# Causal masks of an attention loop: one product over 128 rows of the array, or two over 64 rows

**Trace summary.** The page is one execution under the profiler, slowest core; times in us unless marked ns, Lnnn a source line. Parts: engine busy times, 40 slices in busy tenths (PEclk is TensorE's granted clock), DMA queues, the critical chain, the costliest instruction groups (busy, mean ns, idle before and its releaser), DMA issues.

```text
span 854.3 us, 14654 instructions
## 1 busy us (share of the span) xinstructions
PE 705.5 (83%) x5097; PEld 359.5 (42%) x5097; DVE 638.5 (75%) x1395; ACT 450.4 (53%) x922; POOL 197.2 (23%) x195
## 2 busy tenths in 40 slices
PE   4428788797987999979899899999886899899980
PEld 1116323231232234423444344445333456799880
DVE  7534899899898998997777878577643496888724
ACT  4110324360763877725175377687875356287751
POOL 7900000000000000007231040311101057367670
PEclk9655768695896999977699699799978799599996
DMA  6998310100101010000132031211202301144435
GB/s 154 154 215 161 80 45 1 45 1 11 33 7 53 2 54 3 3 1 2 40 79 60 25 77 39 58 45 33 57 2 99 99 31 49 57 60 69 61 32 151
DMA packets 58810, 47.98 MB, mean 56 GB/s; under 512 B 5745, under 2 KB 52465, under 8 KB 58257
## 3 DMA queue, kind: packets, MB, share of 16 engines
q1 hardware_dynamic: 47986, 37.31, 17.8%
q0 software_dynamic: 10752, 9.73, 7.7%
HBM read 27.89 MB, written 18.94 MB: 55 GB/s over the span
## 4 chain that ended last, share of the span: by engine, by line
PE 50%; DVE 22%; DMA 10%; ACT 6%; issue 6%; POOL 4%; SPq 2%; ACTq 0%; POOLq 0%; DVEq 0%
PE bank L1614 15%; PE bank L1599 12%; DVE part_max L1152 8%; PE bank L1580 5%; DMA acc_d<-arena,add_to 5%; ACT arena L961 3%; DMA k_d<-arena 3%; PE bank L1541 2%; PE bank L1531 2%; PE bank L1603 2%; POOL in_segment L856 2%; PE bank L1584 2%; PE bank L1713 1%; POOL acc_d L893 1%; PE bank L1565 1%
## 5 line engine op out<-in xcount | busy, mean ns | idle before, releaser
L961 ACT ACTIVATE arena<-bank 128x512 f32<-128x512 f32 (+3 forms) x640 | 295.7, 538 | 213.0 <-PE bank L1599 161.8
L1152 DVE TENSOR_REDUCE part_max<-bank 128x1 f32<-128x512 f32 (+3 forms) x640 | 353.6, 604 | 62.8 <-PE bank L1580 35.5
L1580 PE MATMUL bank<-k_stack,q_stack 60*128 60x512 bf16 (+3 forms) x640 | 201.3, 408 | 57.7 <-DVE part_max L1152 37.0
L1599 PE MATMUL bank<-q_stack,k_stack 60*128 60x512 bf16 (+3 forms) x640 | 170.2, 377 | 15.4 <-ACT arena L961 9.9
L1614 PE MATMUL bank<-arena,v_aug 128*32 128x512 f32 (+3 forms) x1280 | 157.1, 564 | 0.6
L1599 PEld LDWEIGHTS bank<-q_stack,k_stack 60*128 60x128 bf16 x640 | 44.9, 95 | 170.6 <-ACT arena L961 149.1
L1580 PEld LDWEIGHTS bank<-k_stack,q_stack 60*128 60x128 bf16 x640 | 53.4, 97 | 121.1 <-DVE part_max L1152 91.3
L856 POOL DMA_INDIRECT in_segment<-cand_at_d,row_of x16 | 15.3, 954 | 306.2 <-DVE segment_of L1244 301.7
L1584 PE MATMUL bank<-hide_q,ident_b 64*128 64x128 bf16 x512 | 70.9, 242 | 0.0
L893 POOL DMA_INDIRECT acc_d<-arena,add_to x39 | 60.7, 1556 | 36.8 <-ACT arena L1041 29.3
L873 POOL DMA_INDIRECT sums_d<-arena,token_of x16 | 25.5, 1592 | 149.4 <-DVE arena L1259 133.4
(11 more groups left out here) (262 smaller groups left out, 827.7 us busy)
## 6 DMA issues: line engine op xcount, KB each, us to landing
arena<-in_fc_dram SPq DMA_DIRECT2D x32, 256.0 KB, 2.8
q_stack<-q_d SPq DMA_DIRECT2D x8, 384.0 KB, 7.5
rows_d<-arena SPq DMA_DIRECT2D x3, 890.5 KB, 6.8
lay1b<-rows_d SPq DMA_DIRECT2D x13, 205.5 KB, 2.8
acc_d<-zeros SPq DMA_DIRECT2D x2, 1088.0 KB, 5.3
q_stack<-in_w_dram SPq DMA_DIRECT2D x1, 2048.0 KB, 9.2
arena<-acc_d SPq DMA_DIRECT2D x8, 256.0 KB, 4.9
q_d<-arena SPq DMA_DIRECT2D x4, 384.0 KB, 8.2
```

Of the source, the lines that this page charges most:

```text
L961: act.activation(probsT[:, n % NP, lo:QC], bank[2 + n % 3][:, lo:QC], ACT.Exp).then_inc(probsT_ready, 1)
L1152: dve.reduce_max(part_max[:, k % 3, j % 2 * (G // 2) + j // 2, a, kc:kc + 1], bank[MAX_BANKS[n % 3]][:, 0:w], AX.X).then_inc(max_read, 1)
L1580: mm = pe.matmul(bank[MAX_BANKS[n % 3]][:, 0:w], q_stack[rows, c, slot, P * a:P * (a + 1)], k_stack[rows, g, QC * kc:QC * kc + w], start=T ...
L1599: mm = pe.matmul(bank[2 + n % 3][:, lo:QC], k_stack[rows, g, P * kt:P * (kt + 1)], q_stack[rows, c, slot, lo:QC], start=True, stop=True)
```

**Starting point.**

| | before |
|---|---|
| median of three runs | 861.05 us |
| the three runs | 853.79, 862.04, 861.05 us |
| profiled execution | 856.12 us, span 854.3 us |
| mean granted TensorE clock | 0.835 of full speed |
| PE busy | 705.5 us (83%) |
| DVE busy | 638.5 us (75%) |
| ACT busy | 450.4 us (53%) |
| POOL busy | 197.2 us (23%) |
| mask products, max side (L1584) | 512, 70.9 us busy |
| mask products, exp side (L1603) | 512, 53.7 us busy |

**Task.**

```python
q = (qkv @ Wq + bq).reshape(B, S, H, dh).transpose(0, 2, 1, 3)
k = (qkv @ Wk + bk).reshape(B, S, KVH, dh).transpose(0, 2, 1, 3)
v = (qkv @ Wv + bv).reshape(B, S, KVH, dh).transpose(0, 2, 1, 3)
qg = q.reshape(B, KVH, G, S, dh)
scores = jnp.einsum('bhgqd,bhkd->bhgqk', qg, k) * scale
rel = jnp.arange(S)[None, :] - jnp.arange(S)[:, None]
bias = slopes.reshape(KVH, G, 1, 1) * rel
bias = jnp.where(causal, bias, -jnp.inf)
attn = jax.nn.softmax(scores + bias[None], axis=-1)
out = jnp.einsum('bhgqk,bhkd->bhgqd', attn, v)
```

**Change tried.** The mask constants lose their dimension of two, and the mask of a unit becomes one product over all 128 rows. It was two products over the 64 rows of the head's half, each of which brought half of the identity's rows. The product reads the same bank and columns. The cost model charges the mask as a step of the whole array that begins when both halves are free, so the computed order of the loop may differ. GpSimd builds the constants with three selections in place of nine.

```diff
@@ Engines.run @@
-            done = self.on_half(j % 2, start, STREAM * width + (2 * STREAM * P + 0.03 if diagonal else 0.01))
+            done = self.on_half(j % 2, start, STREAM * width + 0.01)
+            if diagonal:
+                done = self.on_array(max(self.half), STREAM * P + 0.03)
@@ constants @@
-        ident_b = sb("ident_b", [P, 2, P], BF16)
-        hide_q = sb("hide_q", [P, 2, P], BF16)
-        hide_k = sb("hide_k", [P, 2, P], BF16)
+        ident_b = sb("ident_b", [P, P], BF16)
+        hide_q = sb("hide_q", [P, P], BF16)
+        hide_k = sb("hide_k", [P, P], BF16)
@@ GpSimd, building them @@
-                    for at, turn, base in ((slice(0, P), 0, 0), (slice(0, HALF), 1, HALF), (slice(HALF, P), 1, 0)):
-                        for out, op, fill, step in ((ident_b, ALU.not_equal, 1.0, -1), (hide_q, ALU.is_ge, HIDDEN, -1),
-                                                    (hide_k, ALU.is_ge, HIDDEN, 1)):
...
-                    pool.engine_nop().then_inc(consts_ready, 1)
+                    for out, op, fill, step in ((ident_b, ALU.not_equal, 1.0, -1), (hide_q, ALU.is_ge, HIDDEN, -1),
+                                                (hide_k, ALU.is_ge, HIDDEN, 1)):
+                        last = pool.affine_select(out=out[:, :], in_=out[:, :], compare_op=op, fill=fill, base=0,
+                                                  pattern=[[step, P]], channel_multiplier=-step)
+                    last.then_inc(consts_ready, 1)
@@ TensorE, max unit @@
                     if diagonal:
-                        for u in range(2):
-                            mm = pe.matmul(bank[MAX_BANKS[n % 3]][:, w - P:w], ident_b[mask_rows, u, :],
-                                           hide_q[mask_rows, u, :], start=False, stop=True, skip_group_check=True)
+                        mm = pe.matmul(bank[MAX_BANKS[n % 3]][:, w - P:w], ident_b[:, :], hide_q[:, :],
+                                       start=False, stop=True, skip_group_check=True)
@@ TensorE, exp unit @@
                     if diagonal:
-                        for u in range(2):
-                            mm = pe.matmul(bank[2 + n % 3][:, lo:lo + P], ident_b[mask_rows, u, :],
-                                           hide_k[mask_rows, u, :], start=False, stop=True, skip_group_check=True)
+                        mm = pe.matmul(bank[2 + n % 3][:, lo:lo + P], ident_b[:, :], hide_k[:, :],
+                                       start=False, stop=True, skip_group_check=True)
```

More of the change, by code:

```diff
@@ L792, in _ @@
                 elif n == 1:
-                    pool.memset(ident_b[:, :, :], 0.0)
-                    pool.memset(hide_q[:, :, :], 0.0)
-                    link(pool.memset(hide_k[:, :, :], 0.0))
-                    for at, turn, base in ((slice(0, P), 0, 0), (slice(0, HALF), 1, HALF), (slice(HALF, P), 1, 0)):
-                        for out, op, fill, step in ((ident_b, ALU.not_equal, 1.0, -1), (hide_q, ALU.is_ge, HIDDEN, -1),
-                                                    (hide_k, ALU.is_ge, HIDDEN, 1)):
-                            last = pool.affine_select(out=out[at, turn, :], in_=out[at, turn, :], compare_op=op, fill=fill,
-                                                      base=-step * base, pattern=[[step, P]], channel_multiplier=-step)
-                        link(last)
-                    pool.engine_nop().then_inc(consts_ready, 1)
+                    pool.memset(ident_b[:, :], 0.0)
+                    pool.memset(hide_q[:, :], 0.0)
+                    link(pool.memset(hide_k[:, :], 0.0))
+                    for out, op, fill, step in ((ident_b, ALU.not_equal, 1.0, -1), (hide_q, ALU.is_ge, HIDDEN, -1),
[3 more added lines that the diff above has]
+                    last.then_inc(consts_ready, 1)
             pool.wait_ge(const_rows_out, 16)
@@ L1578, in _ @@
                         pe.wait_ge(max_read, n - 2)
-                    rows, mask_rows = slice(lo, lo + KROWS), slice(lo, lo + HALF)
+                    rows = slice(lo, lo + KROWS)
                     mm = pe.matmul(bank[MAX_BANKS[n % 3]][:, 0:w], q_stack[rows, c, slot, P * a:P * (a + 1)],
@@ L1592, in _ @@
                     rows = slice(HALF * (j % 2), HALF * (j % 2) + KROWS)
-                    mask_rows = slice(HALF * (j % 2), HALF * (j % 2 + 1))
                     if kt == 0 and j == 0:
```

**Outcome.** Change in run time: +10.9%.

| | before | after |
|---|---|---|
| median | 859.93 us (4 runs) | 958.93 us (4 runs) |
| range | 853.79 to 862.04 us | 948.70 to 964.47 us |
| ratio to before | | 1.1093, 95% interval 1.1022 to 1.1164 |
| mask products on TensorE | 1024 of 64 rows | 512 of 128 rows |
| mean granted TensorE clock of the profiled run | 0.835 | 0.797 |

The change makes the kernel 10.9% slower, about 94 us by the ratio.

What follows compares the result with a forecast made beforehand. No single engine bounds the attention loop. Lost overlap of 26 us less 10 us for lone units, plus 8 us for changes, made 24 us of TensorE, halved to about 12 us: 872 us, range 852 to 896.

Steps and rivals of the forecast that it cites:

- the changes between half and whole array: TensorE in the attention loop: some 256 switches between half and whole array at 0.03 us, an estimated 8 us more.
- The share of the chain: Attention loop: TensorE holds half of the chain, so 24 us of added TensorE time become about 12 us.
- the halves lose their independence: Masked units: a whole-array mask waits for both halves; four products take 0.34 us of sending in place of 0.24 us.
- 0.15 us per pair of units: Masked units with company: 350 of 512, as 175 pairs losing overlap at 0.15 us, 26 us more.
- The offset that it took for 256 columns: Score products of 256 columns: 0.11 us, used with 0.06 us per mask to price the lost overlap.
- a lone unit: Masked units standing alone, 162 of 512: one mask pass in place of two, 0.06 us shorter each, 10 us less.
- The forecast for the other side: DVE and ACT hide the lost overlap while lone units wait less: half of 512 times 0.06 us, 846 us; faster: chance 0.14.
- The order computed anew: The loop's order, recomputed from the altered cost of a mask: worth several us either way.

Runs made afterwards that it cites:

- products alone: A separate kernel of TensorE products without waits, 64 units per section, computing nothing of the reference; 512 plus 128 columns took 0.47 us with row changes, 0.27 us without.

**Why the prediction was wrong.**

**The main cause.** A 128-row mask among 60-row score products makes TensorE change its row mode twice in each of 512 masked units, and each change stops it for about 0.10 us; where a unit in the other half ran beside it, that overlap is lost too. In the trace of the changed kernel a 128-column score product starts at 350.54, its mask at 350.69 and the next score at 350.86, where two half masks had been 0.06 us apart. With products alone, 512 and 128 columns took 0.47 us when the rows changed and 0.27 us when they did not. A product of 8 columns over all rows, added behind the half masks of each unit of the kernel before, cost 19%. With the order of before kept, the new masks alone made the kernel 10.8% slower: 92 us for 900 more changes, about 0.10 us each. When the masks were sent in pairs the whole-array masks brought 426 more changes and cost 49 us. The whole change made the kernel 10.9% slower by the ratio (the medians of four runs are 958.93 and 859.93 us), with a forecast of 872 us and a range of 852 to 896 us.

**The step that failed.** The prediction priced the changes between half and whole array at 8 us: some 256 of them at 0.03 us. Both factors were too small. Counted along the order there are 900 more, since almost every mask stands between products of another kind, and each takes 0.10 us of TensorE, 90 us in place of 8. No trace or run shows 0.03 us for a change; it is the figure of the program's own cost model. The trace of before had a better hint. The last half mask starts at 302.39, and its 128 columns take 0.06 us; the value product behind it, which uses all 128 rows, starts only at 302.54:

```profile
302.39 0.21 PE L1584 MATMUL bank<-hide_q,ident_b 64*128 64x128 bf16 x1
302.54 0.85 PE L1614 MATMUL bank<-arena,v_aug 128*32 128x384 f32 x8
```

That leaves 0.09 us at the change, and the prediction didn't use it.

**The share of the chain.** It then halved the added TensorE time, as TensorE held 50% of the chain before. That failed too: with the new masks and the order of before TensorE was busy 813.5 us in place of 705.5 us, 108 us more, and the kernel lost 92 us of them, not 54. A share of before doesn't hold once an engine gets that much more to do. TensorE then held 67% of the chain and DVE, with the same work, 15% in place of 22%.

**What was right.** The direction, and that the halves lose their independence: with products alone 0.10 us of the 0.30 us that a unit of 512 columns loses is overlap (0.17 us with half masks, 0.27 us with 128 rows throughout). The prediction's 0.15 us per pair of units was rather small for that, as this is 0.20 us a pair. The offset that it took for 256 columns is 0.12 us in its rows (302.20 to 302.32), not 0.11 us, which changes little. How much of the lost overlap reaches the end of the kernel is not separated from the changes: the 0.10 us per change in the kernel's time holds both, less the columns saved and less what other engines hide. That it equals the 0.10 us measured with products alone is therefore in part chance; with the added 8-column product it came to 0.18 us.

**What it gained.** The prediction took it that a lone unit gets 0.06 us shorter. A third half mask in each of the 512 units cost 1.0%, 0.02 us each, 9 us in all, so removing one had little to give. The forecast for the other side, 846 us by shorter lone units, asked for 15 us.

**The order computed anew.** The prediction gave it several us either way. That was too small for half masks: the new order with them took 877.52 us, 2.5% more than before. It doesn't explain the result, as the new masks made the kernel 10.8% slower in the old order and 10.9% in the new one.

**What stays open.** The mean granted clock fell as well, from 0.835 to 0.815 with the new masks in the old order. Its part in the 92 us isn't separated; if all of the time had gone with the clock it would be 2.5%, 21 us, which is an upper estimate. Nor is it shown how the loss in the kernel divides into changes and lost overlap.

**What to carry to other kernels.**

When short products sit between products of another row height, count the changes of height along the order of the program and price each from a trace (here 0.10 us), before counting products or columns: with half as many mask products TensorE was busy for 831.3 us in place of 705.5 us. Here two half-height products that keep the height are the better buy: a third one in each unit cost 0.02 us. And grouping work to save such changes must be checked against the buffers that it takes: with the whole-array masks sent in pairs, on three banks, the order had 500 changes fewer, the waits for ACT and DVE to free a bank grew by 69 us, and the kernel took 958.10 against 948.47 us. The same grouping with half masks cost 6.6%.

**What the runs showed of the hardware.**

- Within one half, the weights of the next product are loaded beside the running one. In the kernel of products alone a score starts at 62.00, its mask's weights load at 62.01, and the mask starts at 62.43, when the 512 columns are through at the lower of the two clock levels. The Trainium skill, "TensorE: Matmul & The Clock Gate", section "Part 3: Packing small matmuls — row/col tiling", says in one sentence that a weight load overlaps with running products only where the row group differs, and in another that it is also pulled ahead into a background weight buffer. Here it overlapped in the same rows, which fits the second sentence and not the first, and the measurement decides. Where the height changed, the load was not ahead: in the changed kernel the loader stood idle for 0.23 us and loaded at 351.17, when its mask started.

```profile
62.00 0.63 PE L42 MATMUL bank<-k,q 60*128 60x512 bf16 x1
62.01 0.14 PEld L45 LDWEIGHTS bank<-mask,eye 64*128 64x128 bf16 x1
62.43 0.41 PE L45 MATMUL bank<-mask,eye 64*128 64x128 bf16 x2
```

- A change costs nearly the same at both clock levels. At 1.2 GHz a unit with a whole-array mask took 0.76 us and one with 128 rows throughout 0.53 us (starts at 190.42 and 190.95), which makes 0.11 us a change; at 2.4 GHz it was 0.10 us.
- For its first 84 us, one half working alone, the kernel of products alone ran at the pace of 1.2 GHz though the profile shows a granted clock of 1.00 there. With both halves at work it went over to 0.33 us for two units, the pace of 2.4 GHz, at about 87.5 us. It kept the pace of 2.4 GHz through the halves in turn and the first whole-array masks; from 101 to 190 us the granted clock was 0.50 and the pace that of 1.2 GHz. What moved it is not shown.
